# A two-layer graph network on one core: the edge load re-cut, the score split moved behind two unmatched tiles, and the last pass's gathers held until its matching is done

### Which function is being tuned?

```python
# layer 0: relational attention, 8 types, 8 heads of 32
h_src = h_all[edge_type, src]
h_dst = h_all[edge_type, dst]
scores = einsum('ehd,hd->eh', h_src, attn_src) + einsum('ehd,hd->eh', h_dst, attn_dst)
...
out = segment_sum(h_src * w[..., None], dst, n)
# layer 1: one head over the rows x @ W2
xw = x @ W2
e = leaky_relu((xw @ a_src)[src] + (xw @ a_dst)[dst], 0.2)
ex = exp(e - segment_max(e, dst)[dst])
alpha = ex / (segment_sum(ex, dst)[dst] + 1e-16)
agg = segment_sum(alpha[:, None] * xw[src], dst, n)
```

### What does the change do?

Three things. In `load_edges` the second half of each edge array was read as 97 rows of 1024 bytes and a last row of 5 x 64 bytes; it is now read as the first 80 columns of all 98 rows and the other 176 columns of 97 rows. `score_target0` is gone; its `memset` and `split` run on VectorE in `project0`, behind the one-hot rows of the first two units and the reduction of the keys' maximum. The first LATE = 2 tiles have no matching unit, the later ones make up for them, and the first match waits for the split. In `aggregate` GpSimd waits before its first gather for `made[2]`, which `score2` returns as `(picked, 49)`: the last mask of the matching is multiplied.

```diff
@@ load_edges
-            cut = BH * BLK
+            cut, short = BH * BLK, E - (NB - 1) * BLK
...
-                act.dma_start(raw[0:BH - 1, n, 1, :], v[cut:(NB - 1) * BLK].rearrange("(b e) -> b e", e=BLK)).then_inc(loaded, 16)
-                act.dma_start(raw[BH - 1:BH, n, 1, 0:E - (NB - 1) * BLK].rearrange("b (a e) -> b a e", e=16),
-                              v[(NB - 1) * BLK:E].rearrange("(b a e) -> b a e", b=1, e=16)).then_inc(loaded, 16)
+                act.dma_start(raw[:, n, 1, 0:short], bass.AP(v.tensor, cut, [[BLK, BH], [1, short]])).then_inc(loaded, 16)
+                act.dma_start(raw[0:BH - 1, n, 1, short:BLK], bass.AP(v.tensor, cut + short, [[BLK, BH - 1], [1, BLK - short]])).then_inc(loaded, 16)
@@ project0
-        units_at, v = [], 0
-        for t in range(NT):
-            many = 2 if t < UNITS - NT else 1
+        units_at, v = [range(0)] * LATE, 0
+        for t in range(NT - LATE):
+            many = 2 if t < UNITS - NT + LATE else 1
...
                 pe.wait_ge(hot, v + 1)
                 if v:
                     pe.wait_ge(picked, v)
+                else:
+                    pe.wait_ge(padded, 1)
+                    pe.wait_ge(split_up, 2 * PARTS - 1)
...
-                    if b == 1:
+                    if b == 1 and t >= LATE:
                         match(units_at[t][0])
...
             dve.tensor_reduce(part_max[:], keys[:].rearrange("p t d -> p d t"), AX.X, ALU.max).then_inc(maxed, 1)
+            dve.memset(target[:, NT], 0.0).then_inc(padded, 1)
+            split(dve, split_up, 0, sc, lambda s: target[:, 0:NT, s, :], rest)
...
+LATE = 2
@@ score_target0: removed
-        @block.vector
-        def _(dve):
-            dve.memset(target[:, NT], 0.0)
-            dve.wait_ge(*sc_kept)
-            split(dve, chain, 0, sc, lambda s: target[:, 0:NT, s, :], rest)
@@ aggregate
-def aggregate(nc, tag, c, e, index, table, heads, weights, acc, slots, banks, gate, ride):
+def aggregate(nc, tag, c, e, index, table, heads, weights, acc, slots, banks, gate, ride, begin):
...
         @block.gpsimd
         def _(pool):
+            pool.wait_ge(*begin)
             for b in range(NB):
                 if b >= slots:
                     pool.wait_ge(freed, b - slots + 1)
@@ program
-                              MlpRide(xnt, x, ACT.Gelu, weights, down_ps, gate))
+                              MlpRide(xnt, x, ACT.Gelu, weights, down_ps, gate), made[2])
```

More of the change, by code:

```diff
@@ L728, with project0 @@
 UNITS = G // U
-def project0(nc, c, a, e, xnt, cat, keys, vals, sc_src, target, values, local_row, dst, g):
+def project0(nc, c, a, e, xnt, cat, keys, vals, sc_src, sc, rest, target, values, local_row, dst, g):
     scale = 32 ** -0.5
@@ L738, in project0 @@
                              "diagonal", "max_spread", "max_kept", "lowered", "exped", "q_turned", "q_kept", "summed", "inverted",
-                             "scaled", "own_head", "mo_made", "mo_kept", "g_made") as (
+                             "scaled", "own_head", "mo_made", "mo_kept", "g_made", "padded", "split_up") as (
             block, preset, made, evacuated, landed0, landed1, landed2, hot, masked,
@@ L742, in project0 @@
             diagonal, max_spread, max_kept, lowered, exped, q_turned, q_kept, summed, inverted,
-            scaled, own_head, mo_made, mo_kept, g_made):
+            scaled, own_head, mo_made, mo_kept, g_made, padded, split_up):
         landed, stored = (landed0, landed1, landed2), (stored0, stored1, stored2)
@@ L973, in _ @@
                     act.copy(dst[:, :, :, lo:hi], src.unsqueeze(2).broadcast_to([1, many, H0, hi - lo]))
-def score_target0(nc, sc, rest, sc_kept, target):
-    with Mem(nc) as m, stage(nc, "chain") as (block, chain):
-        @block.vector
-        def _(dve):
-            dve.memset(target[:, NT], 0.0)
-            dve.wait_ge(*sc_kept)
-            split(dve, chain, 0, sc, lambda s: target[:, 0:NT, s, :], rest)
 def segment_softmax(nc, tag, c, e, heads, channels, s, source, out, banks, source_made, s_made, banks_free):
@@ L3161, in program @@
                         joints = find_groups(nc, c, raw, rawf, e, packed, local_row, low_row, total, turn, totalled, block_kept)
-                        sc_kept = front.tiles(AHEAD, NT)
+                        front.tiles(AHEAD, NT)
                         spread_joints(nc, e, *joints)
-                        score_target0(nc, sc, rest, sc_kept, target)
-                project0(nc, c, a, e, xnt, cat, keys, vals, sc_src, target, values, local_row, dst, g)
+                project0(nc, c, a, e, xnt, cat, keys, vals, sc_src, sc, rest, target, values, local_row, dst, g)
             with Mem(nc) as m1:
```

### What did one profiled run look like?

The page is one execution under the profiler, slowest core; times in us unless marked ns, Lnnn a source line. Parts: engine busy times, 40 slices in busy tenths (PEclk is TensorE's granted clock), DMA queues, the critical chain, the costliest instruction groups (busy, mean ns, idle before and its releaser), DMA issues. The chain is left out here.

```text
span 3141.1 us, 44159 instructions
## 1 busy us (share of the span) xinstructions
PE 2451.4 (78%) x12082; PEld 1810.6 (58%) x12082; DVE 1406.7 (45%) x3345; ACT 1080.9 (34%) x2815; POOL 1378.0 (44%) x1391
## 2 busy tenths in 40 slices
PE   3799647777668989999994788777655987775896
PEld 3465334554446768888883455555454766554675
DVE  6655235666664200000006111223577665555767
ACT  2422224444432112322322544435301644442310
POOL 1122277777710140000006677777450777775300
PEclk8899868788878899999997899788855999998998
DMA  5256444444410025665644433333283333333101
GB/s 192 74 164 202 146 111 114 114 114 117 111 56 1 17 96 175 192 194 178 193 159 126 136 106 106 105 106 106 72 307 127 99 103 102 102 102 113 40 1 41
DMA packets 241044, 370.73 MB, mean 118 GB/s; under 512 B 65140, under 2 KB 171073, under 8 KB 240836
## 3 DMA queue, kind: packets, MB, share of 16 engines
q0 software_dynamic: 63632, 179.42, 19.5%
q1 hardware_dynamic: 147058, 157.21, 15.7%
q10 hardware_dynamic: 30146, 31.66, 3.0%
HBM read 306.56 MB, written 61.61 MB: 117 GB/s over the span
## 5 line engine op out<-in xcount | busy, mean ns | idle before, releaser
L1142 POOL DMA_INDIRECT ag_rows<-rows,e_bsrc x392 | 392.4, 1001 | 245.1 <-SPq L1153 114.4
L1360 POOL DMA_INDIRECT at_rows<-values,e_brow x392 | 392.5, 1001 | 143.2 <-issue 99.3
L2565 POOL DMA_INDIRECT cm_rows<-rows,e_bsrc x392 | 371.2, 947 | 139.3 <-issue 96.3
L1436 PE MATMUL at_part<-at_msg,x 128*128 128x265 f32 x880 | 279.4, 462 | 86.3 <-DVE at_msg L1591 55.2
L2645 PE MATMUL cm_part<-cm_rows,cm_one 128*128 x880 | 263.0, 438 | 99.4 <-SPq L2572 83.9
L1167 PE MATMUL banks<-ag_msg,ag_one 128*128 128x258 f32 x880 | 241.9, 410 | 103.3 <-DVE ag_msg L1199 54.8
L2645 PEld LDWEIGHTS cm_part<-cm_rows,cm_one 128*128 128x128 f32 x880 | 173.9, 214 | 182.4 <-issue 161.2
L2086 POOL DMA_INDIRECT je_y<-expert_out,slots x50 | 49.0, 979 | 522.1 <-POOLq L75 507.1
L1436 PEld LDWEIGHTS at_part<-at_msg,x 128*128 128x128 f32 x880 | 181.6, 223 | 161.0 <-DVE at_msg L1591 82.0
L1167 PEld LDWEIGHTS banks<-ag_msg,ag_one 128*128 128x128 f32 x880 | 167.4, 200 | 163.7 <-issue 72.9
L2767 DVE TENSOR_TENSOR h<-h,cm_part 128x256 f32 x220 | 92.3, 420 | 357.5 <-PE cm_part L2645 328.2
(11 more groups left out here) (615 smaller groups left out, 4129.8 us busy)
## 6 DMA issues: line engine op xcount, KB each, us to landing
x_w<-in_L_ffn_W1p SPq DMA_DIRECT2D x32, 1024.0 KB
x_w<-in_L_ffn_W2p SPq DMA_DIRECT2D x32, 1024.0 KB
values<-p_hv ACTq DMA_DIRECT2D x25, 1088.0 KB, 4.9
p_brow<-local_row SPq DMA_DIRECT2D x44, 320.0 KB, 3.9
xn_acc<-local_row SPq DMA_DIRECT2D x44, 320.0 KB, 5.7
xn_acc<-low_row SPq DMA_DIRECT2D x49, 256.0 KB
expert_in<-z_z POOLq DMA_DIRECT2D x8, 1024.0 KB
x_xr<-expert_in SPq DMA_DIRECT2D x32, 256.0 KB, 2.7
```

The costliest lines, as they stand in the source:

```text
L1142: pool.indirect_dma_start(rows[:, b % slots, k, :], None, table, bass.IndirectOffsetOnAxis(index[:, k, b:b + 1], 0)).then_inc(gathered[b % ...
L1360: pool.indirect_dma_start(rows[:, b % RING, k, :], None, table, bass.IndirectOffsetOnAxis(e.block_row[:, k, b:b + 1], 0)).then_inc(gathere ...
L1436: last = pe.matmul(part[:, n % deep, 0:wide], one[:, n // U % 2, k, n % U, :], msg[:, n % 4, k, :], start=(k == 0), stop=(k == K2 - 1))
L2565: pool.indirect_dma_start(rows[:, b % SLOTS, k, :], None, table, bass.IndirectOffsetOnAxis(e.block_src[:, k, b:b + 1], 0)).then_inc(gather ...
```

### How long did it take before?

| | |
|---|---|
| time, median of 3 runs | 3144.34 us (3144.09 to 3144.9) |
| the profiled execution | 3142.89 us, span 3141.1 us |
| TensorE clock over the span | 0.879 |
| busy: PE, DVE, POOL, ACT | 2451.4, 1406.7, 1378.0, 1080.9 us |
| last pass: first and last gather issued | 2285.7, 2886.3 us |
| last pass: first and last weighing of a block (L1199) | 2428.6, 2890.2 us |

### What did the forecast say?

The prediction took transfers to set the first stage's end, VectorE's split the seam, and GpSimd's gather issuing to bound the last pass. Its terms, -4 - 8 + 18 = +6 us, gave 3150 us, range 3142 to 3157.

### Did it help?

The kernel needs nearly the same time, 0.18% more.

| | before | changed |
|---|---|---|
| median | 3141.6 us (40 runs, 3132.92 to 3152.49) | 3146.95 us (40 runs, 3141.41 to 3155.7) |
| ratio | | 1.0018, 95% interval 1.0012 to 1.0024 |
| profiled execution, span | 3141.1 us | 3145.7 us |
| first to last gather of the last pass | 2285.7 to 2886.3 us | 2386.1 to 2889.7 us |

The changed kernel is slower by about 5.5 us.

The account below looks back on a forecast made before the run.

Parts of the forecast that it names:

- the front: First stage and seam before the first projection: 4 us and 8 us less.
- The pass is bound by issuing: Last pass: GpSimd issues gathers back to back, 1.28 us each, 0.30 us apart, and the last one ends the pass.
- The price of the hold: Last pass: some 26 gathers issued at 2430 us instead of 40; fourteen at 1.28 us add 18 us, earlier matching included.
- the 3 us: Matching in the last pass: ends about 3 us sooner, at 2397.4 us, once no gathers run beside it.
- Only the first units of the matching wait: Last pass: gathers beside the matching delay only its first units, so holding them back ends matching about 3 us sooner.
- The first stage: Kernel start: 97-row transfers on one DMA engine shrink from 3 x 97 to 3 x 68 KB, an estimated 4 us less.
- The seam: Before the first projection: the scores' split moves behind TensorE work; 6.1 us plus about 2 us of stalls, together 8 us less.
- the early stalls: Part of the 8 us at the seam before the first projection: about 2 us of stalls go.
- The way to the other side: Broadcasts and matching gain 8 us instead of 3, 97-row transfers 12 instead of 4: about 3137 us; over 0.2% faster had 0.1.

### Why was the prediction right, and where its terms were off?

The forecast was 6 us slower, 3150 us; measured is 3146.95 us, 5.4 us slower by the medians (ratio 1.0018, interval 1.0012 to 1.0024). The main cause: **in the last pass GpSimd issues 392 indirect gathers back to back, 1.29 us each, and that issuing bounds the pass.** Before, 40 of them were issued under the matching, where GpSimd has nothing else to do; held back until the matching is done, they lengthen the queue that sets the end. The hold (GpSimd's wait for the matching's last mask) alone, put on the kernel before, made it slower by a ratio of 1.0044 (1.0031 to 1.0057), some 14 us; without the hold the changed kernel took 0.9975 (0.9965 to 0.9984) of the time before, 8 us less. The two make +6.

The mechanism was right and the number was partly luck. The forecast had 12 us less from the front (first stage and seam before the projection) and 18 us more from the hold; the times say 8 less and 14 more. Two terms were each about 4 us too large and cancelled. Of the chances, 0.44 was on "within 0.2%" and 0.46 on "slower by more"; the measured 0.18% lies with its interval on both sides of that line and favours neither.

Point by point:

- **The pass is bound by issuing: right.** With 14 of the 392 gathers left out and everything else done, the changed kernel became about 17 us faster, by the ratios 0.9964 and 1.0018 to the kernel before; 14 x 1.288 us is 18 us. The same 220 weighings on VectorE then took 465 us instead of 479, so VectorE, TensorE and ScalarE could go faster than they did. In every trace the gap between two gathers is 0.30 us from the 41st on, so no wait for a slot shows there.
- **The price of the hold, forecast as 18 us: too high by about 4.** The forecast counted 14 gathers not yet issued when the first slots come free, at 1.28 us each. The delay at that point was nearly as counted: measured from the first broadcast of the pass, the 41st gather came 16.7 us later than before (17.0 us with the hold alone). By the last gather only 11.8 us of it were left (13.2 with the hold alone). Two sizes were off. The matching ends 6.1 us sooner without gathers beside it (115.2 to 109.1 us), and not 3; the 16.7 us include that. And the forecast took one rate for all kernels, while the 351 gathers behind the 41st followed one another every 1.287 to 1.290 us in the three traces with the full hold and every 1.297 to 1.303 us in the three without it or with half of it; that takes 4 to 5 us off the end in the two comparisons with the kernel before. Why the instruction is shorter there (0.985 to 0.988 us on average against 0.994 to 0.999) is open; the gap is 0.30 us in all, and with the full hold and 14 gathers left out the step was 1.300 us again.
- **How the 3 us were read.** They were taken from the matmuls in 20 us, 306 with gathers and 314 without. Such counts are too coarse: between 2350 and 2370 us, with no gather issued, the same trace has 287. The row to read was VectorE's waits for broadcasts over the whole matching, 15.4 us in the kernel before and 4.2 in the changed one.
- **Only the first units of the matching wait: wrong.** The first unit's mask came 1.5 us later with gathers beside it, and the next 23 units, still beside them, took another 4.3 us more (54.3 against 50.0 us). Nor is it tied to the first half: with the hold cut to the first 24 of 49 units, gathers ran beside the second half, that half took 54.7 us instead of 51.3, and the matching 112.8 us, against 113.7 and 115.2 us without a hold and 108.9 and 109.1 us with the full one. About 40 gathers cost the matching some 4 to 6 us, wherever they fall.
- **That run also shows the shape of the price.** Half the hold cost nothing (ratio 0.9977 against 0.9975 without): 40 gathers take 51 us at 1.28, the first weighing stood 84 us after the 24th unit, and the slots hold no more than 40. So a hold costs nothing while the slots can still be filled before the first weighing; past that it costs most of what it delays them by.
- **The first stage, forecast as 4 us less: 3.1 us** (second stage at 26.1 us instead of 29.2 us). The picture, 97-row transfers through one DMA engine, was right: with 96 rows and one row apart the second stage started at 17.8 us, 8.3 us sooner than with the change as made, and the kernel was 8 us faster in its trace and about 12 (8 to 16) by the times. The Trainium skill, page "DMA: Bandwidth & Descriptors", section "Why a DMA increments its semaphore by 16 and not by 1", states that a transfer is spread over the largest number of engines up to 16 that divides the slowest dimension (of more than one element) on both of its sides; it names 16 for 96 partitions, and by the same rule 97, a prime, gets 1. The traces agree: with 97 rows a DMA share of 0.07, about one sixteenth, at 21 to 23 GB/s from 13 us on until about 24.6 us in the changed kernel (more only from 16 to 18 us, where the transfers issued last move), and with 96 rows such a stretch of only about 2 us. What the picture left out is the node features' last 53 rows, 53 KB, which fit the same one-engine stretch: 3 x 67 + 53 KB at 22 GB/s are an estimated 12 us, and it lasted from 13 to about 24.6 us.
- **The seam, forecast as 8 us less: 7.5 to 9.5 us in the traces.** The projection's first matmul came 10.6 us earlier and its last 12.6 us earlier, 3.1 of it from the first stage; the last 2 us are the early stalls that the forecast had (first to last matmul 231.8 and 232.4 us with the old front, 229.7 to 230.4 us with the new); in three more traces with the same front the last one started at 349.0 to 350.6 us, where two traces with the old front have 360.5 and 362.4 us. The whole front is then 11 us in the traces and 8 us (5 to 11) in the times of the run without the hold, against the 12 forecast; the interval ends at the traces' 11. Whether 4 us are given back later or are noise is open.
- **The way to the other side.** Its mechanism was two gains larger than forecast. Each was there in part: the matching gave 6 us where 8 were needed. The transfers gave 3 where 12 were needed, because the change keeps 97 rows; with 96 rows the second stage started 11.4 us sooner than in the kernel before, so nearly all of the 12 us were to be had.

Not shown by a run of its own: how much of the 8.3 us of the 96-row form comes from the one engine's bytes and how much from the issues that stood behind them on ScalarE's queue. The bytes, 3 x 67 KB at 22 GB/s, an estimated 9 us, can make up all of it.

### What carries over to other kernels?

Before a stream of instructions is held back to clear the way for another stage, divide its count by the issuing engine's rate: where instruction and gap (here 0.95 + 0.30 us) fill the time, the engine's queue is the limit though its busy share reads 76%, and most of the delay that the wait puts on it comes back at the end (12 to 13 of 17 us here). Free is only the part of a wait after which the buffers can still be filled before their first reader comes. Price what the neighbour suffers by its waits for transfers over the whole stage, not by the work done in a few stretches. And look at the row count of small loads at a kernel's start: 96 rows and one ended the stage 8 us sooner than 97.

### What did the runs show of the hardware that was not expected?

- Single issues on ScalarE's queue took up to 7.7 us (8.97 us in the kernel before) in the kernels with 97-row transfers, and at most 0.64 us with 96 rows.
- 40 gathers of 128 rows beside a stream of broadcasts that alone holds the DMA share at 0.81 lengthened the stage by 4 to 6 us, in its first half (two traces) or its second (one), while TensorE kept its busy time and VectorE's rose by at most 2.1 us.
- The same stream of gathers, 0.30 us apart in every trace, ran at 1.287 to 1.290 us each where it started after the matching and at 1.297 to 1.303 us where its first 40 ran beside it, but at 1.300 us too where it started after the matching with 14 gathers left out; the cause is open.
- The first attention scattered between 555.6 and 564.4 us over six traces; in these two the mean of its matmuls was 457 and 472 ns, in the other four 462 to 472 ns.
